# Attention layer of a two-layer kernel: one product for values and row sums, three score places, Q and K stacks loaded by 112 partitions

## The chip, the cores and the metric

The kernel runs on one core of a Trainium2 chip. The metric is the device time of one execution in microseconds. A profile is one execution taken by the hardware profiler; its span runs from the first to the last instruction.

## The reference, cut to what matters

The program has two layers, each with an adaptive layer norm ahead of each of its two parts, over 8 batches of 256 tokens with 512 features. Layer 0 is a selective scan and a gated feed-forward net; the change leaves it as it is. Layer 1 is causal attention with 32 heads of 16 features and rotary positions, and a gated feed-forward net:

```python
q, k, v = (proj(wq), proj(wk), proj(wv))        # (B, 32, 256, 16)
q = _apply_rope(q, sin, cos)
k = _apply_rope(k, sin, cos)
scores = jnp.einsum('bnth,bnsh->bnts', q, k) * (1.0 / math.sqrt(h))
scores = jnp.where(causal, scores, -jnp.inf)
attn = jax.nn.softmax(scores, axis=-1)
out = jnp.einsum('bnts,bnsh->bnth', attn, v)
```

All is fp32. Products with weights are done as three products of a high and a low part (`split3`).

## The kernel before

`layer1` runs one program per engine, and all five walk the same list of steps, `body`, each doing its own part of a step. One call of `body` holds three batches at once: attention of batch b, the projection and the net of batch b-1 (`p`), and the norm, Q and K of batch b+1 (`n`). The order is written out by hand; each engine works its list in order, and SP issues all DMAs in order too. Batches 1 to 5 run in a loop.

**Scores.** The 32 heads are 16 pairs. `scores(b, g)` (lines 1591 to 1610) writes the scores of pair g to one half of the four-bank tile `bank`, and DVE takes the row maxima (line 1514) before pair g+2 may overwrite it. The maxima of all pairs are transposed, split in two parts and sent by DMA (step "shift", line 1397) into rows of the Q stack, so that the second score product already has the maximum subtracted.

**Weights and values.** Then come eight units u of two pairs each. `weigh(b, u)` (1612 to 1632) writes the transposed scores of pairs 2u and 2u+1 to the two halves of `bank`, ACT exponentiates each into `PT` (line 1477), and `values(b, u-1)` (1634 to 1652) multiplies with the values. For each four heads there are two products: `num_of`, in tile `pv`, with the values beside zeros, and `den_of`, in tile `tp`, with a constant matrix `heads` of ones and zeros, which gives the row sums. Four matmuls of 32 output rows run in the four column groups of the array. Two units (`half` 0 and 1) add up in the same place, so a divide belongs to two units.

**Divide.** Step "divide" i (i = 0 to 3, behind u = 3, 5, 7 and at the end): DVE takes the reciprocal of the row sums and multiplies (1530, 1532), ACT rounds the result to the high part (1481), POOL forms the low part (1413). In DVE's list stand beside the divides: "stats" of the batch after next at u = 3 and its "norm1" (line 271) at u = 5. Behind divide 3 comes the next batch: scores 0 and 1, "v" 0 (the value projection, which overwrites `pv` and so waits for divide 3), scores 2 and 3, "v" 1. Step "proj" of the batch waits for the low parts and comes after scores 5.

**Q and K.** ACT and DVE turn Q and K (`front_vector`, `front_scalar`) into a high and a low part, of 512 rows each, and step "split" (line 170) writes each part of two tiles to DRAM scratch. Step "stack" (line 184) reads them back as two stacks `Qs` and `Ks`: for each of two parities 48 rows, which are the 16 features three times (high, high, low and high, low, high), interleaved by three. A half stack (8 pairs) is 12 DMAs of 16 partitions with 8 KB each; rows 48, 49, 112 and 113 of `Qs` hold the maxima, and the same rows of `Ks` ones.

Of the kernel before, what the change touches and what calls it, by code (L numbers as in the profile page):

```python
# [15 lines left out]
P = 128  # L16
# [48 lines left out]
def wait(eng, signal, b, k):  # L65

    eng.wait_ge(signal.sem, signal.at(b, k))
# [8 lines left out]
def program(nc, io, out):  # L76
# [7 lines left out]
        "qk": scratch("s_qk", (2, 2, D, T)),  # L84
# [10 lines left out]
class Front:  # L95


    def __init__(self, nc, ctx, shared):
# [10 lines left out]
        self.cs = sb("cs", [P, 2, 2, T])  # L109
# [4 lines left out]
        self.heads = sb("heads", [P, 3 * HD])  # L114
# [24 lines left out]
        self.rp_out = [S(f"rp_out{j}", 16 * KT) for j in range(2)]  # L139
        self.half_in = [S(f"half_in{j}", 16 * 12) for j in range(2)]  # L140
# [9 lines left out]


# [5 lines left out]
def front_sync(sp, scr, fr, step, b, i):  # L157
# [6 lines left out]
    elif step == "split":  # L164
        s = i % 2
        w, m = i // 2, i % 2
        wait(sp, fr.rph_ready, b, i + 1)
        wait(sp, fr.rpl_ready, b, i + 1)
        for j, t in enumerate((fr.rph, fr.rpl)):
            sp.dma_start(scr["qk"][w, j].rearrange("(f m p) t -> m p f t", f=2, p=P)[m],  # L170
                         t[:, s].bitcast(F32)).then_inc(fr.rp_out[s].sem, 16)
    elif step == "stack":
        for s in range(2):
            wait(sp, fr.rp_out[s], b, 64)
        before(sp, fr.sT_ps, b, (i + 1) * (HP // 2))
        gs = slice(i * (HP // 2), (i + 1) * (HP // 2))
        cols = slice(i * (HP // 2) * T, (i + 1) * (HP // 2) * T)
# [27 lines left out]
def front_gpsimd(pool, fr, step, b, i):  # L205
# [6 lines left out]
    elif step == "ones":  # L212
        pool.memset(fr.Ks.bitcast(F32), 1.0)
    elif step == "features":
        remainder(pool, fr, fr.hh, fr.hl, fr.hf_ready, fr.h_ready, b)
    elif step == "sin":
        s = i % 2
        wait(pool, fr.sin_ready, b, i + 1)
        pool.tensor_tensor(fr.raw[:, s], fr.raw[:, s], fr.cs[:, i % 2, 0].unsqueeze(1).broadcast_to([P, 2, T]),  # L219
# [3 lines left out]
def front_scalar(act, fr, step, b, i):  # L223
# [16 lines left out]
    elif step == "turn":  # L240
        s = i % 2

        if i >= 2:
            wait(act, fr.rp_out[s], b, 32)
        else:
            before(act, fr.rp_out[s], b, 64)
# [6 lines left out]
def front_vector(dve, fr, step, b, i):  # L253
# [20 lines left out]
    elif step == "sin":  # L274
        wait(dve, fr.raw_ready, b, i + 1)
        dve.tensor_tensor(fr.xsin[:, s], fr.raw[:, s], fr.cs[:, i % 2, 1].unsqueeze(1).broadcast_to([P, 2, T]),
# [70 lines left out]
def layer0(nc, io, scr, w0, flag, front):  # L347


    with ExitStack() as ctx:  # L350
# [568 lines left out]
        with nc.Block() as block:  # L919
# [59 lines left out]
            def _(pool):  # L979
# [5 lines left out]
                for j, value in enumerate((1.0, 0.0, 1.0)):  # L985
                    pool.memset(front.heads[:, j * HD:(j + 1) * HD], value).then_inc(set_up.sem, 1)
                pool.wait_ge(set_up.sem, 7)
# [5 lines left out]
            def _(act):  # L993
# [10 lines left out]
                act.wait_ge(set_up.sem, 7)  # L1004
# [192 lines left out]
def layer1(nc, io, scr, out, w0, front):  # L1197


    with ExitStack() as ctx:  # L1200
# [15 lines left out]
        identb, maskb, b12, heads = front.identb, front.maskb, front.b12, front.heads  # L1216
# [15 lines left out]
        fh = front.xo[:, 0].rearrange("p (s t) -> p s t", s=2)  # L1232
# [6 lines left out]
        num_of, den_of = (lambda k, t=t: t[:, k % 2, (k // 2) * T:(k // 2 + 1) * T] for t in (pv, tp))  # L1239
# [17 lines left out]
        att_ready = S("att_ready", 2 * KT)  # L1257
# [152 lines left out]
        def _(pool):  # L1410
# [4 lines left out]
            def part(step, b, i):  # L1415
# [26 lines left out]
        def _(act):  # L1442
            def inner_high(b, i):
# [5 lines left out]
            def part(step, b, i):  # L1449
# [20 lines left out]
                elif step == "weigh":  # L1470
                    for g in (2 * i, 2 * i + 1):
# [5 lines left out]
                        act.activation(PT[:, g % PR], bank[:, 2 * (g % 2):2 * (g % 2) + 2, 0:3 * P], ACT.Exp  # L1477
# [308 lines left out]
```

## Time and profile before

| | us |
|---|---|
| three runs: median (lowest to highest) | 1560.16 (1556.53 to 1569.55) |
| the profiled execution, whole | 1558.03 |
| its span | 1556.2 |
| PE busy, share of the span | 1331.7, 86% |
| DVE busy | 1114.0, 72% |
| ACT busy | 749.7, 48% |
| POOL busy | 216.8, 14% |
| mean granted TensorE clock | 0.946 of full |

The shares are averages over two layers with different limits: layer 0 runs to about 860 us, layer 1 from there to the end. An engine's busy time tells what bounds a stretch only where its idle time is small; the releaser named behind an idle time is the instruction that ended it.

### The profile page before, as it was taken

What the parts mean: (1) busy time and instruction counts of PE and PEld (TensorE: products, weight loads), DVE (VectorE), ACT (ScalarE), POOL (GpSimd) and SP (SyncE); (2) the same over time, 40 slices, a digit from 0 to 9 for tenths busy, and PEclk for the clock granted to TensorE, in tenths of its full rate; (3) what the DMA queues carried; (4) which work ended last, traced back from release to release, by engine and by line L of the source; (5) the groups of instructions that cost most, each with busy time, mean ns of one, the idle gap of its engine ahead of it and who ended that gap; (6) DMA issues with size and microseconds to landing.
All of it is one profiled execution on the core that took longest, in us unless ns stands there. A gap on an engine that the chain in (4) does not pass through costs nothing. (4 is left out here: it accounts for less than half of the span.)

```text
span 1556.2 us, 23773 instructions
## 1 busy us (share of the span) xinstructions
PE 1331.7 (86%) x9154; PEld 996.3 (64%) x9154; DVE 1114.0 (72%) x1035; ACT 749.7 (48%) x1548; POOL 216.8 (14%) x230
## 2 busy tenths in 40 slices
PE   6656798897989889897989769999999999999886
PEld 1244676665767667675767547777676867686665
DVE  3799999999999999999953555555555556454432
ACT  4655666646575664656351343434343343434242
POOL 0000101001010100000120112313131313122112
PEclk9878899999999999999999779999999999999898
DMA  9621211211121121112113552352615161516010
GB/s 367 250 107 55 89 56 68 90 68 38 62 90 55 68 89 68 45 67 96 65 48 102 144 132 68 104 96 76 122 56 135 62 135 61 123 50 137 9 42 21
DMA packets 61592, 140.63 MB, mean 90 GB/s; under 512 B 14240, under 2 KB 31904, under 8 KB 53344
## 3 DMA queue, kind: packets, MB, share of 16 engines
q1 hardware_dynamic: 61536, 139.86, 29.6%
q8 instruction: 38, 0.62, 0.2%
q14 instruction: 18, 0.15, 0.0%
HBM read 113.61 MB, written 25.69 MB: 90 GB/s over the span
## 5 line engine op out<-in xcount | busy, mean ns | idle before, releaser
L754 DVE TENSOR_TENSOR_SCAN l_early<-l_early 128x2048 f32<-128x2048 f32 x64 | 282.8, 4418 | 11.5 <-ACT l_early L608 9.4
L806 PE MATMUL pv<-l_early,fr_ident 128*128 128x256 f32 x1024 | 244.8, 395 | 35.2 <-DVE l_early L763 35.2
L806 PEld LDWEIGHTS pv<-l_early,fr_ident 128*128 128x128 f32 x1024 | 201.6, 199 | 80.8 <-DVE l_early L763 40.3
L608 ACT ACTIVATE l_early<-l_early,l_A 128x255 f32<-128x255 f32 x512 | 210.7, 500 | 49.6 <-DVE l_early L740 35.6
L822 PE MATMUL gu<-l_h2h,w 128*128 128x256 f32 (+1 forms) x704 | 193.8, 312 | 43.3 <-DVE l_hh L780 24.8
L822 PE MATMUL gu<-l_h2l,w 128*128 128x256 f32 (+1 forms) x704 | 178.2, 290 | 0.0
L822 PEld LDWEIGHTS gu<-l_h2h,w 128*128 128x128 f32 (+1 forms) x704 | 137.4, 195 | 57.7 <-DVE l_hh L780 29.0
L832 PE MATMUL op<-w,l_hh 128*128 128x512 f32 (+1 forms) x352 | 164.4, 595 | 8.5 <-DVE l_hh L780 8.5
L1514 DVE TENSOR_REDUCE l_nm<-l_bank 128x6 f32<-128x768 f32 x128 | 118.1, 953 | 72.4 <-PE l_bank L1608 71.5
L763 DVE TENSOR_TENSOR l_early<-l_early,shared 128x2048 f32<-128x2048 f32 x64 | 146.0, 2282 | 0.0
L726 DVE TENSOR_TENSOR l_early<-l_early,shared 128x2048 f32<-128x2048 f32 x64 | 145.3, 2271 | 0.0
L822 PEld LDWEIGHTS gu<-l_h2l,w 128*128 128x128 f32 (+1 forms) x704 | 138.0, 196 | 5.3 <-issue 4.8
L1477 ACT ACTIVATE shared<-l_bank 128x768 f32<-128x768 f32 x128 | 96.8, 808 | 73.6 <-PE l_bank L1630 73.5
L588 POOL TENSOR_TENSOR l_rs<-l_ve,fr_mhalf 128x2 f32<-128x2 f32 x16 | 30.6, 1912 | 646.4 <-ACT l_ve L620 646.4
L1530 DVE RECIPROCAL fr_xo<-tp 128x256 f32<-128x256 f32 x32 | 56.2, 1756 | 71.6 <-PE tp L1649 71.6
L832 PEld LDWEIGHTS op<-w,l_hh 128*128 128x128 f32 (+1 forms) x352 | 62.4, 191 | 61.7 <-issue 48.0
L290 PE MATMUL l_bank<-w 128*128 128x256 f32 x256 | 77.4, 302 | 9.9 <-DVE l_nm L1514 7.9
L1413 POOL TENSOR_TENSOR w<-fr_xo,w 128x256 fp32r<-128x256 f32 x64 | 47.5, 745 | 230.3 <-ACT w L1481 139.2
L290 PE MATMUL pv<-fr_hh,fr_late 128*128 128x256 f32 x256 | 75.7, 296 | 0.8 <-DVE shared L1537 0.8
L291 PE MATMUL l_bank<-w 128*128 128x256 f32 x256 | 75.3, 294 | 0.0
L292 PE MATMUL l_bank<-w,l_wl 128*128 128x256 f32 x256 | 75.0, 293 | 0.0
L239 ACT COPY shared<-pv 128x512 f32<-128x512 f32 x32 | 18.8, 588 | 116.4 <-PE pv L292 100.3
(191 smaller groups left out, 2641.1 us busy)
## 6 DMA issues: line engine op xcount, KB each, us to landing
shared<-s_bc SPq DMA_DIRECT2D x32, 1024.0 KB, 6.1
fr_late<-s_qk SPq DMA_DIRECT2D x192, 128.0 KB, 4.4
shared<-in_wmod SPq DMA_DIRECT2D x4, 2048.0 KB, 13.1
l_early<-in_w SPq DMA_DIRECT2D x8, 1024.0 KB, 13.4
s_qk<-shared SPq DMA_DIRECT2D x32, 256.0 KB, 2.2
s_qk<-fr_rpl SPq DMA_DIRECT2D x32, 256.0 KB, 2.4
shared<-in_w SPq DMA_DIRECT2D x14, 512.0 KB, 4.5
shared<-s_rows SPq DMA_DIRECT2D x24, 256.0 KB, 5.0
```

Of the source, the lines that this page charges most:

```text
L290: pe.matmul(out_, a_h, b_h, start=first, stop=False)
L291: pe.matmul(out_, a_h, b_l, start=False, stop=False)
L292: return pe.matmul(out_, a_l, b_h, start=False, stop=last)
L608: ins = act.activation(dA[:, s, n, 1:T], dt[:, k, 1:T], ACT.Exp, scale=A[:, k, h * NH + n:h * NH + n + 1])
L726: dve.tensor_tensor(w[:, s], dtx[:, k].unsqueeze(1).broadcast_to([P, NH, T]), Bb[:, h], ALU.mult).then_inc(b_ready.sem, 1)
L754: dve.tensor_tensor_scan(ws, dA[:, i % DR].rearrange("p n t -> p (n t)"), ws, 0.0, ALU.mult, ALU.add).then_inc(scanned.sem, 1)
L763: dve.tensor_tensor(w[:, i % WR], w[:, i % WR], Cb[:, i // KT], ALU.mult).then_inc(w_ready.sem, 1)
L806: ins = pe.matmul(ys[:, k], ident[:], w[:, s, n], start=False, stop=(h == HALF - 1 and k % 2 == 1 and n == NH - 1), skip_group_check=True)
L822: ins = pe.matmul(gu[0:r, s, g, :], wk, hk, start=(k == 0 and part_ is h2h), stop=last)
L832: ins = pe.matmul(op[:, t, :], hh[0:r, s, t * P:(t + 1) * P], w0f[0:r, a:a + D], start=(m == 0), stop=(m == MI - 1))
L1477: act.activation(PT[:, g % PR], bank[:, 2 * (g % 2):2 * (g % 2) + 2, 0:3 * P], ACT.Exp).then_inc(exp_ready.sem, 1)
L1514: dve.tensor_reduce(nm[:, :, :, i].rearrange("p c r -> p r c"), bank[:, 2 * (i % 2):2 * (i % 2) + 2, 0:3 * P] .rearrange("p r (c n) -> p r ...
```

## The change

Each unit of values does one product in place of two. Its left side is 16 columns of values beside 16 columns of ones, ones first in the second unit of a divide; the two units no longer add up but stand side by side in `pv` (`first_of`, `second_of`), each with 16 rows of values and 16 of row sums. The divide sorts them: with two 0/1 columns `side` ACT and DVE gather the row sums in `fh` and the values in `sums`, a shuffle moves the row sums by 16 partitions, and reciprocal and product follow; POOL now makes the high part as well. `tp` becomes a third place for the weights' scores. The scratch of Q and K holds the stack as it is read, 112 rows a pitch of 17 KB apart, so that a half stack is two DMAs of 112 partitions; each split writes six blocks in place of two, and the host permutes the columns of the projections to suit.

```diff
-        "qk": scratch("s_qk", (2, 2, D, T)),
+        "qk": scratch("s_qk", (2, QKR, HP + 1, T)),      # QKR = 64 + 3 * HD
...
     elif step == "split":
...
-        for j, t in enumerate((fr.rph, fr.rpl)):
-            sp.dma_start(scr["qk"][w, j].rearrange("(f m p) t -> m p f t", f=2, p=P)[m],
-                         t[:, s].bitcast(F32)).then_inc(fr.rp_out[s].sem, 16)
+        for j in range(3):
+            t = fr.rpl if j == (2, 1)[w] else fr.rph
+            row = 64 * par + HD * j
+            for f in range(2):
+                sp.dma_start(scr["qk"][w, row + 8 * f:row + 8 * f + 8, 0:HP], t[:, s, f].bitcast(F32)
+                             ).then_inc(fr.rp_out[s].sem, 16)
+    elif step == "ones":
+        sp.wait_ge(fr.ones_ready.sem, 1)
+        for w in range(2):
+            sp.dma_start(scr["qk"][w, 3 * HD:64, 0:HP], fr.Ks[3 * HD:64].bitcast(F32)).then_inc(fr.pad_out.sem, 16)
     elif step == "stack":
...
         for w in range(2):
-            stack = (fr.Qs, fr.Ks)[w]
-            for par in range(2):
-                for j in range(3):
-                    rows = slice(64 * par + j, 64 * par + 3 * HD, 3)
-                    part_ = (j == 2, j == 1)[w]
-                    sp.dma_start(stack[rows, gs].bitcast(F32).rearrange("d g t -> d (g t)"),
-                                 scr["qk"][w, int(part_)].rearrange("(d r g) t -> r d (g t)", r=2, d=HD)[par][:, cols]
-                                 ).then_inc(fr.half_in[i].sem, 16)
+            sp.dma_start((fr.Qs, fr.Ks)[w][0:QKR, gs].bitcast(F32), scr["qk"][w, :, gs]
+                         ).then_inc(fr.half_in[i].sem, 16)
...
-        num_of, den_of = (lambda k, t=t: t[:, k % 2, (k // 2) * T:(k // 2 + 1) * T] for t in (pv, tp))
+        first_of, second_of = (lambda k, h=h: pv[:, k % 2, h * T:(h + 1) * T] for h in range(2))
+        def slot(g):
+            return (bank[:, 0:2], bank[:, 2:4], tp[:])[(g + 2) % 3]
...
-                    pool.memset(V[:, :, :, HD:2 * HD], 0.0).then_inc(v_zero.sem, 1)
+                    pool.memset(V[:, :, :, HD:2 * HD], 1.0).then_inc(v_zero.sem, 1)
                 elif step == "divide":                                        # GpSimd
+                    wait(pool, att_ready, b, 5 * i + 5)
+                    pool.tensor_tensor(ath[:, i], fh[:, i % 2], one[:].broadcast_to([P, T]), ALU.mult
+                                       ).then_inc(ath_ready.sem, 1)
                     low(atl[:, i], fh[:, i % 2], ath[:, i], atl_ready, ath_ready, b, i + 1)
...
                 elif step == "divide":                                        # ScalarE
-                    wait(act, att_ready, b, 2 * i + 2)
-                    act.copy(ath[:, i], fh[:, i % 2]).then_inc(ath_ready.sem, 1)
+                    wait(act, pv_done, b, 2 * i + 2)
+                    if i >= 2:
+                        wait(act, atl_ready, b, i - 1)
...
+                    act.activation(fh[:, i % 2], second_of(i), ACT.Copy, scale=side[:, 0:1]).then_inc(part_ready.sem, 1)
+                    act.activation(sums[:, i % 2], second_of(i), ACT.Copy, scale=side[:, 1:2]).then_inc(part_ready.sem, 1)
...
                 elif step == "divide":                                        # VectorE
-                    wait(dve, pv_done, b, 2 * i + 2)
-                    if i >= 2:
-                        wait(dve, atl_ready, b, i - 1)
-                    dve.reciprocal(fh[:, i % 2], den_of(i)).then_inc(att_ready.sem, 1)
-                    wait(dve, att_ready, b, 2 * i + 1)
-                    dve.tensor_tensor(fh[:, i % 2], num_of(i), fh[:, i % 2], ALU.mult).then_inc(att_ready.sem, 1)
+                    s = i % 2
+                    wait(dve, part_ready, b, 2 * i + 2)
+                    dve.scalar_tensor_tensor(fh[:, s], first_of(i), side[:, 1:2], fh[:, s], ALU.mult, ALU.add
+                                             ).then_inc(att_ready.sem, 1)
+                    wait(dve, att_ready, b, 5 * i + 1)
+                    dve.scalar_tensor_tensor(sums[:, s], first_of(i), side[:, 0:1], sums[:, s], ALU.mult, ALU.add
+                                             ).then_inc(att_ready.sem, 1)
+                    dve.stream_shuffle(fh[:, s], fh[:, s], [(j + HD) % 32 for j in range(32)]
+                                       ).then_inc(att_ready.sem, 1)
+                    wait(dve, att_ready, b, 5 * i + 3)
+                    dve.reciprocal(fh[:, s], fh[:, s]).then_inc(att_ready.sem, 1)
+                    wait(dve, att_ready, b, 5 * i + 4)
+                    dve.tensor_tensor(fh[:, s], sums[:, s], fh[:, s], ALU.mult).then_inc(att_ready.sem, 1)
...
@@ weigh (TensorE) @@
-                o = lambda g, r: bank[:, 2 * (g % 2) + r, :]
+                o = lambda g, r: slot(g)[:, r, :]
                 for g in pairs:
-                    if g >= 2:
-                        wait(pe, exp_ready, b, g - 1)
-                    else:
-                        before(pe, fh_ready, b, 2 * (g + 1))
+                    if g >= 3:
+                        wait(pe, exp_ready, b, g - 2)
+                    elif g > 0:
+                        before(pe, fh_ready, b, 2 * g)
@@ values (TensorE) @@
-                    for of in (num_of, den_of):
-                        for j in range(KT):
-                            left = V[:, s, KT * k + j, vs] if of is num_of else heads[:, vs]
-                            ins = pe.matmul(of(k)[32 * j:32 * j + 32, ts], left, PT[:, (2 * u + j // 2) % PR, j % 2, cs_],
-                                            start=(half == 0 and s == 0), stop=(half == 1 and s == 1),
-                                            skip_group_check=True)
+                    for j in range(KT):
+                        ins = pe.matmul((first_of, second_of)[half](k)[32 * j:32 * j + 32, ts], V[:, s, KT * k + j, vs],
+                                        PT[:, (2 * u + j // 2) % PR, j % 2, cs_], start=(s == 0), stop=(s == 1),
+                                        skip_group_check=True)
@@ v (TensorE) @@
-                        before(pe, att_ready, b, 2 * KT)
+                        before(pe, att_ready, b, 5 * (KT - 1) + 2)
```

## Rows read from the trace of the kernel before

**Rows 1.** Busy time by stretch: start:end, length, PE, PEld, DVE, ACT, POOL, PEclk, DMA, GB/s.

```profile
1067.00:1148.00 81.00, 76.12 (x732) 58.62 (x731) 44.00 (x65) 32.94 (x59) 22.06 (x25) 1.00 0.40 95
1165.50:1184.00 18.50, 18.47 (x329) 12.35 (x329) 10.13 (x14) 10.97 (x17) 3.23 (x5) 1.00 0.70 189
```

**Rows 2.** Timeline of PE, batch 3: start, us, engine, line, operation [idle before <-releaser].

```profile
1166.95 0.61 PE L1587 MATMUL l_bank<-fr_identb,fr_maskb 128*128 128x256 bf16 x4
...
1168.10 0.64 PE L1649 MATMUL pv<-shared 128*32 128x256 f32 x8
1168.55 0.62 PE L1649 MATMUL tp<-shared,fr_heads 128*32 128x256 f32 x8
...
1169.54 0.61 PE L1587 MATMUL l_bank<-fr_identb,fr_maskb 128*128 128x256 bf16 x4
...
1183.99 0.39 PE L1587 MATMUL l_bank<-fr_maskb,fr_identb 128*128 128x256 bf16 x2
...
1186.49 0.50 PE L290 MATMUL pv<-w,fr_hh 128*128 128x512 f32 x1 [0.93 <-DVE fr_xo L1532]
...
1189.38 0.39 PE L1587 MATMUL l_bank<-fr_maskb,fr_identb 128*128 128x256 bf16 x2
```

**Rows 3.** Timeline of ACT, batch 3.

```profile
1168.05 1.51 ACT L1477 ACTIVATE shared<-l_bank 128x768 f32<-128x768 f32 x2 [1.53 <-PE l_bank L1630]
1170.65 1.51 ACT L1477 ACTIVATE shared<-l_bank 128x768 f32<-128x768 f32 x2 [1.08 <-PE l_bank L1630]
...
1194.91 0.56 ACT L193 ACTIVATE fr_hf<-tp,fr_colA 128x256 f32<-128x256 f32 x1 [0.31 <-PE tp L299]
1195.38 0.56 ACT L193 ACTIVATE fr_hh<-tp,fr_colA 128x256 fp32r<-128x256 f32 x1
```

**Rows 4.** Timeline of DVE, batch 3.

```profile
1155.22 0.48 DVE L1559 SCALAR_TENSOR_TENSOR fr_xo<-l_bank,fr_b,fr_xo 128x256 f32<-128x256 f32 x1 [1.12 <-ACT fr_xo L1493]
1155.62 1.22 DVE L284 SCALAR_TENSOR_TENSOR fr_rpl<-shared 128x512 fp32r<-128x512 f32 x1
...
1171.46 0.42 DVE L1532 TENSOR_TENSOR fr_xo<-pv,fr_xo 128x256 f32<-128x256 f32 x1
1171.81 1.00 DVE L271 TENSOR_SCALAR fr_xa<-fr_xa,fr_mv,fr_rs 128x512 f32<-128x512 f32 x2
...
1184.21 1.76 DVE L1530 RECIPROCAL fr_xo<-tp 128x256 f32<-128x256 f32 x1 [1.89 <-PE tp L1649]
1186.01 0.43 DVE L1532 TENSOR_TENSOR fr_xo<-pv,fr_xo 128x256 f32<-128x256 f32 x1
1186.55 1.82 DVE L1514 TENSOR_REDUCE l_nm<-l_bank 128x6 f32<-128x768 f32 x2
```

**Rows 5.** Timeline of POOL, batch 3.

```profile
1182.87 0.74 POOL L1413 TENSOR_TENSOR w<-fr_xo,w 128x256 fp32r<-128x256 f32 x1 [4.45 <-ACT w L1481]
```

**Rows 6.** Timeline of the DMA issues on SP, batch 3.

```profile
1170.79 17.84 SPq L184 DMA_DIRECT2D fr_late<-s_qk  x24
```

**Rows 7.** The same, batch 0.

```profile
904.16 0.47 SPq L170 DMA_DIRECT2D s_qk<-fr_rpl  x1
904.68 2.45 SPq L1397 DMA_DIRECT2D fr_late<-shared  x4
```

**Rows 8.** Timeline of PE: four waits, in batches 0, 6 and 7.

```profile
908.73 1.03 PE L1587 MATMUL l_bank<-fr_identb,fr_maskb 128*128 128x256 bf16 x4 [4.99 <-DMA fr_late<-shared]
...
928.70 1.31 PE L1587 MATMUL l_bank<-fr_identb,fr_maskb 128*128 128x256 bf16 x4 [4.33 <-ACT shared L1477]
...
1431.19 0.39 PE L1587 MATMUL l_bank<-fr_maskb,fr_identb 128*128 128x256 bf16 x2 [1.53 <-DMA fr_late<-s_qk]
...
1511.37 0.79 PE L290 MATMUL pv<-w 128*128 128x512 f32 x1 [3.57 <-POOL w L1413]
```

**Rows 9.** Busy time by stretch, as rows 1, behind the last two of these waits.

```profile
1432.40:1435.70 3.30, 3.30 (x11) 2.52 (x12) 1.57 (x2) 0.00 (x0) 0.73 (x1) 0.51 0.99 161
...
1511.40:1517.70 6.30, 6.30 (x15) 4.95 (x16) 0.00 (x0) 0.00 (x0) 0.00 (x0) 0.51 0.00 0
```

More of the change, by code:

```diff
@@ L138, in __init__ @@
         self.xa_in, self.colA_in = S("xa_in", 16), S("colA_in", 16)
-        self.rp_out = [S(f"rp_out{j}", 16 * KT) for j in range(2)]
-        self.half_in = [S(f"half_in{j}", 16 * 12) for j in range(2)]
+        self.rp_out = [S(f"rp_out{j}", 16 * 12) for j in range(2)]
+        self.half_in = [S(f"half_in{j}", 16 * 2) for j in range(2)]
+        self.ones_ready, self.pad_out = S("ones_ready", 0), S("pad_out", 0)
         self.bn_done, self.var_ready = S("bn_done", TT), S("var_ready", 1)
@@ L243, in front_scalar @@
         if i >= 2:
-            wait(act, fr.rp_out[s], b, 32)
+            wait(act, fr.rp_out[s], b, 96)
         else:
-            before(act, fr.rp_out[s], b, 64)
+            before(act, fr.rp_out[s], b, 192)
             if isinstance(b, int) and b == 0:
@@ L984, in _ @@
                 pool.memset(front.one[:], 1.0).then_inc(set_up.sem, 1)
-                for j, value in enumerate((1.0, 0.0, 1.0)):
-                    pool.memset(front.heads[:, j * HD:(j + 1) * HD], value).then_inc(set_up.sem, 1)
-                pool.wait_ge(set_up.sem, 7)
+                pool.wait_ge(set_up.sem, 4)
                 part("stats1", 0, 0)
@@ L1230, in layer1 @@
         colB = sb("colB", [P, 24])
-        fh = front.xo[:, 0].rearrange("p (s t) -> p s t", s=2)
+        fh, sums = (front.xo[:, j].rearrange("p (s t) -> p s t", s=2) for j in range(2))
+        side = sb("side", [P, 2])
         fhh, fhl = (piece(12)[:, j * 2 * T:(j + 1) * 2 * T].rearrange("p (s t) -> p s t", s=2) for j in range(2))
@@ L1503, in _ @@
         def _(dve):
+            for j in range(2):
+                dve.tensor_reduce(side[:, j:j + 1], ident[:].rearrange("p (q r) -> p q r", r=2 * HD)[:, :, j * HD:(j + 1) * HD],
+                                  AX.XY, ALU.add).then_inc(side_ready.sem, 1)
+            dve.wait_ge(side_ready.sem, 2)
             def part(step, b, i):
@@ L1594, in scores @@
                 if g % (HP // 2) == 0:
-                    wait(pe, half_in[g // (HP // 2)], b, 16 * 12)
+                    wait(pe, half_in[g // (HP // 2)], b, 16 * 2)
                 if g >= 2:
@@ L1598, in scores @@
                 else:
-                    before(pe, exp_ready, b, HP - 1 + g)
+                    before(pe, exp_ready, b, HP - 2 + g)
                 o = lambda r: bank[:, 2 * (g % 2) + r, :]
@@ L1640, in values @@
                 if half == 0 and k >= 2:
-                    wait(pe, att_ready, b, 2 * (k - 1))
+                    wait(pe, att_ready, b, 5 * (k - 2) + 2)
                 wait(pe, exp_ready, b, 2 * u + 2)
@@ L1753 @@
     theta = 1.0 / 10000.0 ** (np.arange(0, HD, 2, dtype=np.float32) / np.float32(HD))
-    feature = np.arange(2)[None, :, None] * (P // H) + (np.arange(P) // H)[:, None, None]
+    feature = (np.arange(P) // HP)[:, None]
     angle = (theta[feature] * np.arange(T, dtype=np.float32)).astype(np.float32)
-    cs = f(np.stack([np.cos(angle), np.sin(angle)], 2).astype(np.float32))
+    cs = f(np.stack([np.cos(angle), np.sin(angle)], 1).astype(np.float32))
     mask = np.where(np.arange(P)[None, :] > np.arange(P)[:, None], -1e30, 0).astype(np.float32)
```

34 lines of the change are left out of this document (19 added, 15 removed).

## The prediction

> **What bounds the kernel now.** I read the busy time by stretch first: a middle batch of layer 1 takes 81.0 us, of which TensorE is busy 76.1, and in the stretch of weights and values it has no gap at all [rows 1]. So layer 1 (batches 0 to 7, from 860 us on) is TensorE's, and the change lies wholly in it. The timeline of TensorE in batch 3 then shows the unit of that stretch: weights of one u from 1166.95 to 1168.10 (1.15 us), values from there to 1169.54 (1.44 us), eight times, and behind it three marks: scores 0 and 1 at 1183.99, "v" 0 at 1186.49 after 0.93 us of waiting for VectorE's divide, scores 2 at 1189.38 [rows 2]. Then the timelines of ACT and DVE beside it, because the change moves work onto both [rows 3, 4].
>
> **Part 1, the product.** The den_of product goes: from 1168.10 to 1168.55 the 256-column half, and about half as much (0.22) for the 128-column half: a unit falls from 2.59 to 1.94 us [rows 2]. I take 0.65 x 8 = 5.2 us per batch; the same in 8 batches is 41 us, if nothing else ends later.
>
> **Part 2, three score places.** An exponential pair starts 1.1 us after its unit's first matmul and ends 1.51 us later, 2.6 us in all [rows 2, 3]. At 1.94 us per unit the two old places would make the second diagonal of a unit wait some 0.5 us for the exponential before; with three, it needs one that ends at +1.9 us and asks for it at +2.2. So this part gains nothing by itself and keeps part 1's 0.65. Values 7 still waits for its own exponentials: unit 7 starts at 1176.00 (1166.30, one unit's saving before 1166.95, plus 5 x 1.94), values 7 at 1178.7 rather than 1177.9 (2.7 us behind unit 7's start), and the end of values moves from 1183.99 to 1179.5, 4.5 us instead of 5.2. tp is now a score place, but its next user comes after values 7, which has waited for all exponentials: nothing.
>
> **Part 3, the divide.** This is the term that decides. Before, it costs DVE a reciprocal (1.80 start to start) and a product (0.35 when the next stands ready) [rows 4], 2.15 us. Now there are five steps: first scalar_tensor_tensor 0.48 and 0.04 for the wait on itself (0.52), the second 0.40 to the next start, shuffle, reciprocal 1.80, product 0.35 [rows 4]. The shuffle is in no row. Bounds: nothing (a step cannot give time back, and no row shows DVE doing two at once) and 0.92 (two passes of the 0.42 that a plain two-input pass of 256 columns takes, each with its wait); I take the one pass, 0.46, as the nearest row. Sum 3.53 us per divide, 1.4 more than before.
> A page bears on this one: the Trainium skill, "VectorE: DVE Perf Modes", section "The perf-mode tier table", lists the shuffle in its slow form alone, 2400 ns for 2048 columns against 2293 for a two-input fp32 operation. Its estimate would be 0.11 us more per divide, 0.4 per batch; no row of before shows a shuffle.
> On ACT the divide is now two activations from PSUM, 0.47 start to start by the nearest row, behind the exponentials of u = 3, 5 and 7 [rows 3]. ACT has 1.94 - 1.39 = 0.55 us free per unit, so the 0.94 delays the next pair by 0.35 us, which the third place takes up: nothing on TensorE. POOL gets one more pass of 0.74 beside its 0.74 [rows 5]; only proj, over 6 us later, and the second next divide wait for it.
> Now the queue of DVE. The parts of divide 0 are ready at 1171.8 (unit 3 starts at 1168.24, +2.5 for its exponentials, +0.94 and a hop). From there DVE does not stop: divide 0, norm1 (0.86), divides 1, 2, 3. The second step of divide 3, which "v" 0 waits for, ends at 1171.8 + 3 x 3.53 + 0.86 + 1.0 = 1184.25. "v" 0 starts at 1184.35 instead of 1186.49: **of 5.2 us saved, 2.1 are left**. Before it, TensorE has finished scores 0 and 1 at 1181.0 and stands 3.35 us. Behind divide 3 the maxima of scores 0 wait too: DVE is free at 1186.8, the first maximum is out at 1187.75, scores 2 could start at 1187.85, 1.5 us before 1189.38.
>
> **Part 4, the clock.** A wait of 3.57 us in batch 7 is followed by 6.3 us at a granted clock of 0.51, TensorE fully busy [rows 8, 9]: that is the 1.2 GHz level, and 6.3 us at it do the work of 3.2. The wait of 1.53 us in batch 6 is followed by half clock too, 3.3 us of it, which cost 1.6 [rows 8, 9]. The waits of 0.93 us before "v" 0 in the middle batches are not. The new wait of 3.35 us lies beside the first of these in every batch, so I charge it with 1.7 to 3.2 us, 2.3 in the middle: "v" 0 then ends when the maxima are long out, and the batch gains 2.14 - 2.3 = -0.2 us. The page "TensorE: Matmul & The Clock Gate" of the Trainium skill, section "Why this matters for your kernels", says that such idle gaps between bursts are to be avoided, as the clock is then halved; the trace agrees with 0.51 behind the 3.57 us.
>
> **Part 5, the stacks.** 24 issues, 17.84 us of SP per batch, become 4 [rows 6], and the writes go from 8 to 24 issues. The bytes rise (1.83 instead of 1.57 MB per half stack, 0.77 instead of 0.51 MB per split). A half stack asked for at 1169.5 and moved at the 189 GB/s of that stretch [rows 1] is in at about 1179.2, before scores 0; were it 2 us later, the wait for "v" 0 would cover it. Pitch of 17 KB: its worth lies inside that cover, so nothing. The split's four more issues at 0.47 delay what stands behind them on SP by 1.9 us: the shift rows. In middle batches TensorE shows no wait for them; in batch 0 it already waits for them 4.99 us at 908.73 [rows 7, 8], so 1.9 us are lost there. The side sums, the padding rows and the fills are outside any wait.
>
> **Sum.** Batches 1 to 5: 5 x -0.2 = -1. Batch 0: the 4.33 us wait at 928.70, of ACT behind the old divide [rows 8], goes, since ACT no longer waits for DVE; less 1.9, and about 0.6 more back from the later stand before "v": +3 with a clock loss like before. Batch 6 has no norm1 and loses a DMA wait of 1.53 with its clock loss: +2. Batch 7 ends in the chain divide 3, POOL, proj. It has no norm1, DVE stands 0.3 us twice for the parts, and ends divide 3 at 1186.6 in batch 3's times against 1186.44; two POOL passes (1.48) take the place of a cast and one: with both, about -0.7. Together 3 us: the profiled execution of 1558.0 us becomes 1555; it stands 2.1 below the median of 1560.16 us, and with half of that back I say **1556 us**.
>
> **Rivals.**
> (a) TensorE keeps its clock through the wait, or loses it briefly. Then batches 1 to 5 gain 1.5 each, batch 0 4.4, batch 6 3.5, batch 7 -0.7: 15 us, 1543 to 1545. For it: in the middle batches the 1.3 us waits before inner 0 mostly leave the clock at 1.00 [rows 1]. Against: rows 8, 9. Chance 0.16.
> (b) DVE is not in the way: the divides take at most 2.65 us each, so that "v" 0 comes as soon as scores 0 and 1 are done. Then 4.4 us per batch, 35 in all: 1525. Against: the reciprocal alone is 1.76. Chance 0.07.
> (c) Slower: VectorE and POOL, which now has two passes beside every divide, get in each other's way. The row shows it: a 0.68 us pass of line 284 took 1.22 beside POOL's work [rows 4]. With 0.6 more per divide, 3 x 0.6 = 1.8 us come on top before "v" 0; the batch goes from -0.2 to some -2.7, batch 7 to -3: with batch 0 about 18 us, 1576. It decides from the point where divide time and clock loss together eat the 2.1 us, which is nearly reached. Chance 0.14.
> (d) The wide loads do not come faster than 24 small ones, or the third place is not used: 5 us to either side of 1558. Chance 0.05.
> My forecast has 0.58 with its own range of 1549 to 1565.
>
> **Range and chances.** The ends of the shuffle (0.46 less or more, three times ahead of "v" 0) move a batch by 1.4 us either way. Range 1540 to 1573, which takes in (a) and most of (c). About 1% (15.6 us) is what runs from 1556.5 to 1569.6 can tell from no change. Faster than 1544.6: all of (b), half of (a), a little of the forecast, 0.22; slower than 1575.8: half of (c) and a tail, 0.12; within: 0.66.
>
> **What would show it.** Values on TensorE 0.79 us per unit and units 1.94 apart; the DVE timeline without a gap from the first divide step to the maxima of scores 0; a wait of 3 to 4 us before "v" 0, put down to DVE's second step; granted clock near 0.5 somewhere in the 8 us behind it, in most batches; period of a middle batch near 81 us. The forecast is wrong if DVE has gaps in that stretch, if a divide takes under 3.2 or over 3.9 us, or if the clock stays at 1.00 behind the wait.

## The result: slightly slower, with the middle batches as long as before

| | before | after |
|---|---|---|
| median of 20 runs each (lowest to highest), us | 1560.76 (1556.53 to 1569.55) | 1568.07 (1560.78 to 1574.67) |
| profiled execution, its span | 1558.03, 1556.2 | 1564.19, 1562.4 |
| PE busy in the span | 1331.7 | 1311.5 |
| DVE busy | 1114.0 | 1156.9 |
| mean granted clock | 0.946 | 0.929 |

The ratio is 1.0049 with an interval of 1.0037 to 1.0061: slower, where a small gain was forecast. It is within 1%, and inside the range of 1540 to 1573, but 12 us above the forecast, and on the other side of no change. The median lies 3.9 us above the profiled execution, and all that follows on stages is read from one profile of each kernel.

**The unit is what was forecast.** The timeline of TensorE in batch 3 after (start us, busy us, engine, line, operation, tiles and shapes, in brackets the idle time before and what ended it):

```profile
1178.23 0.62 PE L1614 MATMUL l_bank<-fr_identb,fr_maskb 128*128 128x256 bf16 x4
...
1179.39 0.86 PE L1674 MATMUL pv<-shared 128*32 128x256 f32 x16
1180.18 0.39 PE L1614 MATMUL tp<-fr_identb,fr_maskb 128*128 128x256 bf16 x2
...
1189.00 0.45 PE L1614 MATMUL l_bank<-fr_maskb,fr_identb 128*128 128x256 bf16 x2 [3.33 <-DMA fr_late<-s_qk]
...
1191.37 0.79 PE L294 MATMUL pv<-w,fr_hh 128*128 128x512 f32 x1
1191.96 0.63 PE L295 MATMUL pv<-w,fr_hh 128*128 128x512 f32 x1
1192.39 0.63 PE L296 MATMUL pv<-w,fr_late 128*128 128x512 f32 x1
```

Weights start at 1178.23 and again at 1180.18: 1.95 us per unit instead of 2.59 [rows 2], of which values are 0.79. But behind values 7 stands a wait that the forecast did not have. Scores 0 of the next batch is held 3.33 us by a DMA, the half stack. The wait is there behind the values of each batch from 1 on: 3.72, 2.41, 3.33, 2.97 and 2.90 us in batches 1 to 5, 5.00 in batch 6. Before, only two of these six waits showed over 1 us in the profile, 1.36 and 1.53 (the second is in [rows 8]). The forecast had put its wait 1.5 us further on, before "v" 0; that one shows no idle time here.

**The clock falls behind the DMA wait.** Busy time by stretch around it (length; busy PE, PEld, DVE, ACT, POOL with counts; granted clock; DMA share; GB/s):

```profile
1185.60:1189.00 3.40, 0.07 (x4) 0.01 (x1) 3.30 (x7) 0.84 (x2) 1.34 (x2) 1.00 0.98 248
1189.00:1191.40 2.40, 2.40 (x13) 1.27 (x13) 2.30 (x7) 0.00 (x0) 1.34 (x2) 0.54 1.02 256
1191.40:1196.00 4.60, 4.60 (x13) 3.63 (x12) 3.55 (x4) 0.00 (x0) 1.34 (x2) 0.50 0.55 142
```

During the wait TensorE does nothing and the DMA engines are full, at 248 GB/s. Then TensorE is busy without a break for 7 us, at a granted clock of 0.50 to 0.54, the 1.2 GHz level: "v" 0's matmuls follow each other every 0.43 us (0.23 at full clock, as in the timeline of the last experiment, from 1180.61 to 1180.84). That is 3.5 us lost behind a wait of 3.3.

**VectorE is as late as forecast.** Its timeline in the same stretch:

```profile
1177.74 0.48 DVE L1549 SCALAR_TENSOR_TENSOR fr_xo<-pv,l_side,fr_xo 128x256 f32<-128x256 f32 x1 [3.41 <-ACT fr_xo L1498]
1178.26 0.48 DVE L1552 SCALAR_TENSOR_TENSOR fr_xo<-pv,l_side,fr_xo 128x256 f32<-128x256 f32 x1
1178.67 0.01 DVE L1554 LOAD_MASK_SELECT fr_xo<-fr_xo  x1
1178.67 0.45 DVE L1554 STREAM_SHUFFLE fr_xo<-fr_xo 128x256 f32<-128x256 f32 x1
1179.16 1.75 DVE L1557 RECIPROCAL fr_xo<-fr_xo 128x256 f32<-128x256 f32 x1
1180.94 0.43 DVE L1559 TENSOR_TENSOR fr_xo<-fr_xo 128x256 f32<-128x256 f32 x1
1181.29 1.29 DVE L275 TENSOR_SCALAR fr_xa<-fr_xa,fr_mv,fr_rs 128x512 f32<-128x512 f32 x2
...
1186.03 0.48 DVE L1549 SCALAR_TENSOR_TENSOR fr_xo<-pv,l_side,fr_xo 128x256 f32<-128x256 f32 x1
...
1189.55 0.48 DVE L1549 SCALAR_TENSOR_TENSOR fr_xo<-pv,l_side,fr_xo 128x256 f32<-128x256 f32 x1
1190.07 0.48 DVE L1552 SCALAR_TENSOR_TENSOR fr_xo<-pv,l_side,fr_xo 128x256 f32<-128x256 f32 x1
...
1193.29 0.96 DVE L1536 TENSOR_REDUCE l_nm<-l_bank 128x6 f32<-128x768 f32 x1
```

A divide takes 3.52 us from its first step to the next divide's (1186.03 to 1189.55; forecast 3.53), the shuffle starts 0.49 before the reciprocal (forecast 0.46), and there is no gap from the first divide to the maxima. The step that "v" 0 needs ends at 1190.55. At full clock and without the DMA wait scores 0 and 1 would be done by 1187.2, so VectorE's wait of some 3.4 us stands right behind the DMA's, hidden by it. Two causes cover one another: removing one uncovers the other.

**Why the half stack is late.** The timeline of SP's queue (issue start, time of the issues):

```profile
1172.98 0.43 SPq L1412 DMA_DIRECT2D out<-shared  x1
1173.61 0.38 SPq L1396 DMA_DIRECT2D shared<-s_x  x1
1174.19 0.65 SPq L1397 DMA_DIRECT2D l_colB<-s_cols  x1
1175.04 0.34 SPq L1398 DMA_DIRECT2D shared<-s_rows  x1
...
1176.17 8.04 SPq L189 DMA_DIRECT2D fr_late<-s_qk  x4
```

The profile's page of after gives the sizes: `out` and `s_x` 512 KB each, `s_rows` 256 KB twice, `fr_late<-s_qk` 896 KB for each of two transfers of a half stack, 10.0 us from issue to landing in the median. So 1.5 MB were asked for just ahead of the 1.8 MB of the half stack: 3.4 MB together. From the first issue until scores 0 may start the DMA engines moved at 249 GB/s:

```profile
1173.00:1189.00 16.00, 12.07 (x181) 7.45 (x181) 12.27 (x24) 11.88 (x20) 3.88 (x6) 1.00 0.92 249
```

At that rate 3.4 MB take 13.7 us, to 1186.7. In the 16.0 us 4.0 MB moved; the other 0.6 MB fit the second half stack, whose two issues (the last of the four in that row) went out at 1183.44, beside the first. The chain of waits of this stretch says the same in one piece:

```profile
1176.55 12.33 DMA fr_late<-s_qk
...
1189.00 0.45 PE l_bank L1614 x2
```

**The balance.** The five middle batches from shift to shift (from the subtraction of that step on VectorE in batch 1 to the one in batch 6), before, then after (columns as above):

```profile
985.65:1393.95 408.30, 383.49 (x3653) 296.44 (x3653) 220.11 (x322) 164.67 (x295) 110.27 (x125) 0.99 0.38 93
```

```profile
991.55:1400.55 409.00, 369.92 (x3013) 283.04 (x3013) 246.85 (x401) 172.44 (x315) 123.29 (x145) 0.95 0.39 112
```

TensorE has 640 matmuls fewer and is busy 13.6 us less, and idle 14.3 us more (39.1 instead of 24.8): 0.7 us longer in all. Read in steps of 1 us, it was busy at half clock for about 35 us after and 7 before; half of the difference, 14 us, is lost work. So the product saved about 27.6 us (13.6 + 14, an estimate from these readings), against the forecast's 5 x 5.2 = 26; the clock took one half of it and the waits the other.

The rest of the 6.2 us between the profiles lies before the first shift row is written. The last write of layer 0's x leaves at 858.13 before and 860.93 after (2.8 us); over all the profiles below it lies anywhere from 858.1 to 863.0, whatever the kernel. From there to the first shift it is 46.1 us before and 49.0 after (3.0). Batch 0 took 81.45 and 81.59, batch 6 0.4 less, the rest is equal: in batch 7 TensorE's wait for the low parts of divide 3 grew from 3.57 us [rows 8] to 8.53, by about as much as the shorter values saved.

### The profile page after: what moved, and what is told of

It reads as the page before. It is cut to its first block, busy times and chain, and to the rows that moved or that the text cites. A ratio compares the mean times of both kernels' runs of the same rounds, so it can differ in the third digit from the quotient of the medians.

```text
span 1562.4 us, 21966 instructions
## 1 busy us (share of the span) xinstructions
PE 1311.5 (84%) x8130; PEld 975.5 (62%) x8130; DVE 1156.9 (74%) x1165; ACT 762.1 (49%) x1580; POOL 237.1 (15%) x259
## 4 chain that ended last, share of the span: by engine, by line
DVE 34%; PE 27%; issue 15%; ACT 8%; DMA 4%; POOL 4%; SPq 2%; DVEq 0%; ACTq 0%; POOLq 0%
DVE l_early L758 10%; DVE l_early L730 7%; DVE l_early L767 5%; PE pv L294 5%; PE pv L295 4%; PE pv L296 4%; DMA fr_late<-s_qk 4%; PE l_bank L1614 2%; POOL shared L223 2%; DVE l_sg L780 2%; PE op L836 1%; PE gu L826 1%; ACT l_early L612 1%; PE l_bank L1632 1%; PE l_bank L294 1%
## 5 line engine op out<-in xcount | busy, mean ns | idle before, releaser
L810 PE MATMUL pv<-l_early,fr_ident 128*128 128x256 f32 x1024 | 250.8, 401 | 31.4 <-DVE l_early L767 31.4
L810 PEld LDWEIGHTS pv<-l_early,fr_ident 128*128 128x128 f32 x1024 | 205.0, 203 | 79.2 <-DVE l_early L767 36.9
L1614 PE MATMUL l_bank<-fr_maskb,fr_identb 128*128 128x256 bf16 x256 | 54.1, 296 | 36.3 <-DMA fr_late<-s_qk 27.3
L1489 ACT ACTIVATE shared<-l_bank 128x768 f32<-128x768 f32 x80 | 63.4, 814 | 20.2 <-PE l_bank L1657 20.2
L295 PE MATMUL pv<-fr_late 128*128 128x256 f32 x256 | 72.6, 284 | 0.0
```

The lines of the kernel that those rows point to most:

```text
L295: pe.matmul(out_, a_h, b_l, start=False, stop=False)
L810: ins = pe.matmul(ys[:, k], ident[:], w[:, s, n], start=False, stop=(h == HALF - 1 and k % 2 == 1 and n == NH - 1), skip_group_check=True)
L1614: pe.matmul(o[:, 0:4 * P].rearrange("p (c n) -> p c n", c=2)[:, :, 0:P], left[:], right[:].unsqueeze(1).broadcast_to([P, 2, P]), start=Tru ...
```

## The experiments

The theory after this reading: (1) the loss is at the start of layer 1 and in batch 0, from the wider splits, and the gain of the middle batches is eaten by the DMA wait, VectorE's chain and the clock. The rivals: (2) the new product itself is the slower part, through VectorE; (3) it is the pitch of 17 KB; (4) the DMA wait is the one cause. The expectations, written ahead of each run, have letters of their own: W is the writes and loads of Q and K, D the divide's time on VectorE with the clock, C the clock that falls behind the waits. Ratios are against the kernel before, measured beside each; two runs are best compared by their ratios, and "behind after" compares with 1.0049.

**The product without the stacks.** The change, with `split`, `stack`, `s_qk` and the rest of the stacks' side as before.

```diff
-        "qk": scratch("s_qk", (2, QKR, HP + 1, T)),
+        "qk": scratch("s_qk", (2, 2, D, T)),
...
-        for j in range(3):
+        for j, t in enumerate((fr.rph, fr.rpl)):
...
```

> The change without its stacks: split, stack, scratch and column order are those of the kernel before; product, score places and divide are those of the kernel after. Theory W (the writes and loads of Q and K are what makes the changed kernel slow: 24 issues of 0.61 us where the kernel before has 8, a first stack asked for 8.5 us later at the start of layer 1, and half stacks that land after TensorE asks for them): the time falls from 1568 to 1556 to 1560 us, the start of layer 1 is as before, scores 0 wait for no DMA in the middle batches and TensorE stands 3.3 us before v 0 for DVE's second divide step instead, with the clock at half behind it. Theory D (the divide's DVE time and the clock are the loss): 1565 us or more, since all of that is still in.

1561.08 us, 1.0009 (0.9995 to 1.0023), between what the two theories said. The product alone gives nothing either: against theory W's expectation scores 0 waits 1.6 to 5.0 us for the old half stack in the middle batches, and half clock follows (33 us of it in all). The 24 issues of 128 KB stand behind the same `out` and loads. Nor is the start of layer 1 as before: from the last write of x to the first shift it is 48.5 us, against 46.1 before and 49.0 after. Scores 0 comes in time here, but ACT's high part of `w` now waits for the sums of `side` and starts 1.6 us behind that write instead of 1.2; "v" 0 waits 1.22 us for the low part behind it (before: 0.31), and all of its 12 matmuls follow at half clock, where before the clock came back after 6. In after, the late stack hides this. Batch 0 takes 77.33 us, 4.1 less than before.

**The stacks without the product.** The kernel before, with the other half of the diff.

```diff
+        "qk": scratch("s_qk", (2, QKR, HP + 1, T)),
...
+            sp.dma_start((fr.Qs, fr.Ks)[w][0:QKR, gs].bitcast(F32), scr["qk"][w, :, gs]
+                         ).then_inc(fr.half_in[i].sem, 16)
```

> The stacks alone: the kernel before with split, stack, scratch of 17 KB pitch and column order of the kernel after; values and row sums are two products, two score places, old divide. Theory W: slower than before by 3 to 8 us (1564 to 1569), 3 of them before batch 0's weights. Theory D: within 2 us of 1560.8.

1565.99 us, 1.0039 (1.0022 to 1.0056). The two parts add up: 0.09% and 0.39% against 0.49% for the whole. Its middle batches show no DMA wait over 1 us and take 409.32 us for five (408.30 before): there values end later by all that the product would save, and the half stack is in. It loses at the start: scores 0 of batch 0 waits 6.59 us for its stack and the second score product 8.31 for the shift rows, against 4.39 and 4.99 before; to the first shift it is 48.9 us, and batch 0 takes 85.09 us. Rival 2 falls as the cause of the slowdown: VectorE's longer divide is not in this kernel at all, and the kernel that has it alone is not slower beyond its interval.

**A pitch of 16 KB.**

```diff
-        "qk": scratch("s_qk", (2, QKR, HP + 1, T)),
+        "qk": scratch("s_qk", (2, QKR, HP, T)),
```

> The changed kernel with Q and K rows 16 KB apart in the scratch instead of 17. If rows at a power of two share a part of the memory, a half stack takes longer than 10.0 us to land and scores 0 wait over 3 us more per batch: 1580 to 1600 us. If the pitch does not matter: 1568 us as the changed kernel, half stacks landing in 10 us.

1564.18 us, 1.0025 (1.0012 to 1.0038), some 4 us faster than with 17 KB, which neither of the two expectations had. The queue of SP at the start of layer 1, first after, then this kernel:

```profile
844.27 1.20 SPq L175 DMA_DIRECT2D s_qk<-shared  x2
845.51 1.18 SPq L175 DMA_DIRECT2D s_qk<-fr_rpl  x2
846.74 2.48 SPq L175 DMA_DIRECT2D s_qk<-shared  x4
...
855.84 0.81 SPq L189 DMA_DIRECT2D fr_late<-s_qk  x2
```

```profile
843.75 0.80 SPq L175 DMA_DIRECT2D s_qk<-shared  x2
844.60 0.95 SPq L175 DMA_DIRECT2D s_qk<-fr_rpl  x2
845.59 1.92 SPq L175 DMA_DIRECT2D s_qk<-shared  x4
...
850.92 0.79 SPq L189 DMA_DIRECT2D fr_late<-s_qk  x2
```

A split issue takes 0.61 us with 17 KB and 0.46 with 16 (4.86 and 3.67 for the eight shown), and the first stack goes out at 855.84 and 850.92, against 847.31 before. Reading may gain a little from 17 KB: a transfer of a stack lands 10.0 us after its issue with it and 10.7 without, the DMA waits ahead of scores 0 in the middle batches sum to 15.3 and 20.7 us, and these batches take 409.00 and 412.83. One profile of each can't tell this from the spread; the half clock (31 us here) is there with either. So rival 3 holds for about half of the loss, at the start of layer 1 and in batch 0 (81.59 us with 17 KB, 78.63 with 16), and for nothing in the middle batches.

**Two score places.** The third place is left out; the waits on the exponentials are set to suit.

```diff
-            return (bank[:, 0:2], bank[:, 2:4], tp[:])[(g + 2) % 3]
+            return bank[:, 2 * (g % 2):2 * (g % 2) + 2]
```

> The changed kernel with two score places (tp unused by the weights). Units grow from 1.94 to about 2.45 us, so values end 3.5 us later per batch. Theory W and D alike say that this lies under the wait for the stacks and the divide: 1566 to 1570 us. If TensorE's own work set the pace, it would be 1585 or more.

1580.42 us, 1.0125 (1.0102 to 1.0148): 12 us behind after, well over what was expected. The timeline of TensorE:

```profile
1180.01 0.39 PE L1614 MATMUL l_bank<-fr_identb,fr_maskb 128*128 128x256 bf16 x2 [0.31 <-ACT shared L1489]
1182.46 0.39 PE L1614 MATMUL l_bank<-fr_identb,fr_maskb 128*128 128x256 bf16 x2 [0.31 <-ACT shared L1489]
...
1197.57 0.79 PE L294 MATMUL pv<-w,fr_hh 128*128 128x512 f32 x1 [2.93 <-DVE fr_xo L1552]
...
1237.63 0.58 PE L294 MATMUL l_bank<-w 128*128 128x256 f32 x1 [1.32 <-DVE l_nm L1536]
```

A unit takes 2.45 us (1180.01 to 1182.46) instead of 1.95, with a wait for ACT's exponential in each of the later units; values end 2.6 us later in batch 3 (33.9 us behind the shift instead of 31.3). The five middle batches take 427.01 us instead of 409.00, 3.6 more each, which is more than the units add. The waits cover a part of it, as was expected. Scores 0 waits 2.3 us for the half stack in two batches, in three "v" 0 waits 2.0 to 2.9 us for VectorE, as the row at 1197.57 shows, and in batch 3 "v" 0 starts 38.40 us behind the shift, against 37.00 in after: 1.4 us later, where values end 2.6 later. Another 1.5 us is clock in a place that the units do not touch. The net's first product (step inner 0) waits 1.3 us for VectorE in every batch of both kernels; behind it the clock stays at 1.00 in four of five middle batches of after and falls in all five here, to 0.71 over the stretch, so that the transposed maxima come 5.9 us behind that product and not 4.35. Half clock is 46 us here in all.

**The loads behind the stack.** The load of the next projection (1.0 MB) goes behind the first half stack, and the second half stack waits for the first to land. This tells rival 4 from theory 1.

```diff
 elif step == "stack":
+        if i == 1:
+            wait(sp, fr.half_in[0], b, 16 * 2)
...
-                if u == (4 if isinstance(b, int) and b == 0 else 0):
+                if isinstance(b, int) and b == 0 and u == 4:
...
+                    if not (isinstance(b, int) and b == 0):
+                        part("load", b, 0)
```

> The changed kernel with SP's list alone altered: the five small loads of step load stand behind the first half stack instead of ahead of it, and the second half stack is asked for when the first has landed. Same bytes. If the DMA queue is what holds scores 0 (theory W), their wait falls from 3 us to under 1 us in the middle batches; then v 0 waits for DVE's second divide step instead, 1 to 1.5 us after scores 1, and only 0.7 to 1 us per batch comes back: 1562 to 1566 us. If scores 0 wait as before, the bytes and not their order are the matter.

1561.75 us, 1.0005 (0.9995 to 1.0015). The DMA wait is gone; the timeline of TensorE shows what stood behind it:

```profile
1193.20 0.51 PE L296 MATMUL pv<-w,fr_hh 128*128 128x512 f32 x1 [3.43 <-DVE fr_xo L1556]
...
1194.56 0.63 PE L298 MATMUL pv<-w,fr_late 128*128 128x512 f32 x1
1194.98 0.63 PE L296 MATMUL pv<-w,fr_hh 128*128 128x512 f32 x1
```

This is the forecast's own stretch: 3.43 us of waiting for the divide's second step (forecast 3.35), and half clock 1 us later (0.39 us per matmul becomes 0.63). The five middle batches take 409.13 us, no less than after's 409.00: the wait has changed its name and kept its length. So rival 4 falls for the middle batches in the profiles. Yet the median is 6 us under after's, which is nearly all of the slowdown. The two profiled executions took the same time (1564.25 and 1564.19), but this one is the slowest of its kernel's 12 and after's is the second fastest of its 20, so the profiles don't hold the 6 us, and where they lie is not shown. That the order of the loads made the sign, by the timed runs, is not ruled out.

**VectorE relieved.** norm1 two units earlier, and the last product of a divide on POOL.

```diff
 if u == 3:
     do("stats", nn)
+    do("norm1", nn)
     do("stack", n, 0)
-if u == 5:
-    do("norm1", nn)
...
+                    pool.tensor_tensor(fh[:, i % 2], sums[:, i % 2], fh[:, i % 2], ALU.mult).then_inc(prod_ready.sem, 1)
...
-                    dve.tensor_tensor(fh[:, s], sums[:, s], fh[:, s], ALU.mult).then_inc(att_ready.sem, 1)
```

> The changed kernel with less on DVE ahead of v 0: norm1 stands at u = 3 ahead of the first divide, in DVE's idle 3.4 us, and the divide's last product is POOL's. DVE's chain is 0.86 + 3 x 0.35 = 1.9 us shorter. If the half stack alone holds the start of the next batch, nothing comes back: 1566 to 1570 us, with scores 0 waiting for the DMA as before. If DVE alone holds it: 1.9 us per batch, 1553 to 1557 us.

1571.63 us, 1.0067 (1.0043 to 1.009). Nothing comes back while the DMA stands in front: scores 0 waits 3.1 to 4.7 us for it, 3.91 in batch 3. The time is a little over the 1566 to 1570 us expected for this case.

**Both.** With the old stacks (the first experiment's kernel with loads last and VectorE relieved), and with the new ones.

> The product, places and divide of the change with the stacks of the kernel before, the loads behind the first half stack, norm1 early and the last product on POOL. If DMA and DVE hold the batch in turn and the clock falls in the wait that is left, taking both away at once gives more than the sum of each: the wait before v 0 is under 2 us, the granted clock stays at 1.00 in most middle batches, 2 to 3.8 us per batch come back: 1535 to 1550 us. If the clock falls all the same: 1552 to 1558.

1552.05 us, 0.9934 (0.9914 to 0.9954): what was expected if the clock falls all the same.

> The whole change with both reliefs (order of the loads, second half stack held, norm1 early, last product on POOL). Middle batches as in the kernel with the old stacks or better, the start of layer 1 3 us later and batch 0 3 us later: 1538 to 1556 us.

1561.63 us, 1.0003 (0.9987 to 1.0018), over the 1538 to 1556 that were expected. With the old stacks both reliefs together give 9 us on the 1561.08 of the first experiment; neither was run alone there. With the new stacks VectorE's relief adds nothing to the 1561.75 of the loads' order alone. So the timed runs do not show that both together give more than the sum of each; the traces show that each alone leaves a wait of over 3 us near the same place. What is left is a wait of about 2 us, for the half stack in the one and for VectorE in the other (2.39), and as much half clock as in after, 39 and 36 us in the middle batches. Some of it now stands behind the wait of 1.3 us ahead of inner 0 too, in three and in four of the five batches; before the change that happened in two, in after in one.

**The wait filled.** If the clock is what the waits cost, then useless work in their place should be faster than none. In after, 13 matmuls of 512 columns into a free tile stand ahead of scores 0; their result is used by nothing.

```diff
+            def fill(n):
+                for _ in range(n):
+                    pe.matmul(tp[:, 0, :], high[0][:, 0:P], high[0][:, 0:D], start=True, stop=True)
...
+                if g == 0 and not (isinstance(b, int) and b == 0):
+                    before(pe, exp_ready, b, HP)
+                    fill(13)
```

> The changed kernel with 13 useless matmuls of 512 columns (0.23 us each, 3.0 us) on TensorE between the last values of a batch and scores 0 of the next, into tp, which nobody reads. They stand in the wait of 2.4 to 5.0 us for the half stack. Theory C (most of what the shorter values save is lost to the granted clock that falls behind that wait: 35.8 us of TensorE work at half clock in the five middle batches, 6.7 before): the clock stays at 1.00 behind most waits, up to 2.9 us per batch come back, 1552 to 1560 us. If the clock loss is not what it costs: 1568 us or, as the filler reaches beyond the wait at times, up to 1573.

1558.07 us, 0.9986 (0.9971 to 1.0001): 10 us faster than after, by added work alone. TensorE's timeline in batch 3:

```profile
1187.24 3.26 PE L1620 MATMUL tp<-fr_late 128*128 128x512 f32 x13
1190.55 0.39 PE L1614 MATMUL l_bank<-fr_maskb,fr_identb 128*128 128x256 bf16 x2
...
1192.27 0.50 PE L294 MATMUL pv<-w,fr_hh 128*128 128x512 f32 x1 [0.15 <-DVE fr_xo L1552]
1192.61 0.39 PE L295 MATMUL pv<-w,fr_hh 128*128 128x512 f32 x1
```

The useless work takes 3.26 us, as long as the wait; scores 0 and "v" 0 behind it run at full speed, and VectorE's step has come meanwhile (0.15). In two other batches of this profile 1.54 and 2.15 us of DMA wait remain behind the fill, with half clock after them: 20 us of it in all against after's 35. The profiled execution took 1562.52 us, 4.4 over its own median, and its middle batches are no shorter (409.86 us): that the fill is worth 10 us rests on the timed runs, and where it gains is seen better in the next pair.

**Filled and relieved.** Ten matmuls ahead of "v" 0 in the kernel with all of the change, eight ahead of scores 0 in the one with the old stacks.

> The kernel with all reliefs and 10 such matmuls (2.3 us) ahead of v 0, in its wait of 2.39 us for DVE. Theory C: 1561.6 minus up to 15 us, 1545 to 1553. Otherwise 1561 to 1565.

1543.42 us, 0.9882 (0.9863 to 0.9901), 18 us under the same kernel without the fill.

> The fastest so far (new product and places, old stacks, reliefs; 1552) with 8 such matmuls (1.85 us) ahead of scores 0, in its wait of 2.1 us for the half stack. Theory C: 39.6 us of work at half clock in its middle batches fall to under 10, 1535 to 1545 us. Otherwise 1552 to 1556.

1537.61 us, 0.9854 (0.9838 to 0.987), the fastest here: 23 us under the kernel before and 14 under the same kernel without the fill (12.5 by the ratios). Its TensorE in batch 3:

```profile
1175.52 0.86 PE L1677 MATMUL pv<-shared 128*32 128x256 f32 x16 [0.67 <-ACT shared L1487]
1176.30 2.14 PE L1616 MATMUL tp<-fr_late 128*128 128x512 f32 x8
1178.51 0.39 PE L1610 MATMUL l_bank<-fr_maskb,fr_identb 128*128 128x256 bf16 x2
...
1180.27 0.50 PE L289 MATMUL pv<-w,fr_hh 128*128 128x512 f32 x1 [0.18 <-DVE fr_xo L1550]
1180.61 0.40 PE L290 MATMUL pv<-w,fr_hh 128*128 128x512 f32 x1
1180.84 0.39 PE L291 MATMUL pv<-w,fr_late 128*128 128x512 f32 x1
```

And its five middle batches from shift to shift, above them the same kernel without the fill:

```profile
989.94:1396.15 406.21, 371.65 (x3013) 285.42 (x3013) 237.00 (x381) 172.26 (x315) 136.33 (x165) 0.95 0.39 94
```

```profile
988.87:1380.63 391.76, 366.39 (x3053) 281.24 (x3053) 237.13 (x382) 172.27 (x315) 136.52 (x165) 1.00 0.40 97
```

With 40 useless matmuls more TensorE is busy 5.3 us less and idle 9.2 us less; half clock falls from 39 us to 3, and a batch from 81.2 to 78.4 us. In this form 3.3 of the product's 5.2 us per batch reach the end.

## Why the prediction was wrong, step by step

- **Product (part 1): right.** 1.95 us per unit against 1.94; 27.6 us in five batches against 26.
- **Three places (part 2): held.** Without the third the forecast had a wait of some 0.5 us per unit; it measured 0.50 (2.45 less 1.95), and 12 us in all. The end of values moved by 4.5 us, as forecast (31.3 us behind the shift instead of 35.8).
- **Divide (part 3): right in its sum and its chain.** 3.52 against 3.53, no gap, 3.43 us of wait against 3.35 once the DMA is out of the way. The Trainium skill's page "VectorE: DVE Perf Modes", section "The perf-mode tier table", lists a shuffle of 2048 columns at 2400 ns and a two-input operation at 2293. The prediction's estimate of 0.11 us more per divide took that difference whole; for 256 columns an eighth of it, 0.01 us, is the estimate by the page's figures. The trace has 0.45 for the shuffle beside 0.42 to 0.48 for the two-input passes, and can't tell so little.
- **Clock (part 4): right in kind, too small.** 2.3 us per batch was forecast; 14 us more in five batches is 2.8 each.
- **Stacks (part 5): the wait that failed.** "A half stack asked for at 1169.5 ... is in at about 1179.2" set 9.7 us from request to landing and left the queue out. It measured 12.8 (1176.17 to 1189.00): `out`, `s_x` and the rows asked for ahead of it and the second half beside it fit the 3 us that were missed; with the loads behind it scores 0 had no DMA wait. "Were it 2 us later, the wait for "v" 0 would cover it" was too simple: the cover works only for what is as late as VectorE, and the wait moved ahead of scores 0 and 1, so that their 1.5 us came behind it and at half clock. The sum of a middle batch came out all the same (0.14 us lost, 0.2 forecast), since the DMA wait is as long as the one for VectorE that it hides. That was luck.
- **Splits and the start of layer 1 (part 5): mis-sized or put at nothing; with the wait above, what made the sign.** The stacks' side is worth 0.39% of the 0.49%, by the run that has it alone, and the pitch about half of the loss. Issues of 0.47 us were taken from the old rows [rows 7]; they took 0.61. "Pitch of 17 KB: ... nothing" measured 4 us of loss. The start of layer 1 had no term at all, though the splits stand ahead of its first stack on SP: 3.0 us. "The side sums ... are outside any wait" failed as well: ACT's first work in layer 1 waits for them, and with the old stacks, where no late stack hides it, the start still loses 2.4 us. In batch 0 the shift wait went from 4.99 to 8.24 us, 3.25 where 1.9 was charged, and the +3 came out at -0.1; the 4.33 us for ACT [rows 8] did go.
- **Batches 6 and 7:** +2 was 0.4, as the DMA wait grew from 1.53 to 5.00 rather than go; -0.7 was 0.
- Rival (c) is refuted: with two POOL passes beside it a divide keeps its 3.52 us. Rival (a) failed: half clock follows the new wait in all five middle batches and in batch 6. Rival (b) failed: a divide takes 3.52 us, not 2.65. Of rival (d) the first half holds: the wide loads do not come sooner, with DMA waits ahead of scores 0 of 14.3 us in the middle batches with the old stacks and 15.3 with the new; its price, 5 us to either side of 1558, is passed.

Together: a forecast gain of 3.3 us, less 3.0 at the start, 3.1 in batch 0 and 1.6 in batch 6, plus 0.3 in the middle and 0.7 in batch 7, is a loss of 3.4. The other 2.8 us between the profiles are layer 0's, and the median stands 3.9 us above the profiled execution, where 1 was forecast. Whether some of layer 0's part belongs to the change, whose first splits run beside layer 0's last steps, stays open: one profile of each kernel can't tell it from the spread.

## What to carry to other kernels

Shortening a stretch on the engine that sets the time moves its end towards everything that was timed for the old length: before counting the gain, list for that new moment each transfer with all that its queue carries in front of it and beside it, and each chain on another engine. Two such waits at one place hide each other, so that removing one of them uncovers the other; an experiment on one alone then says little of either. And where each wait costs its length again in clock, a wait that can't be removed is cheaper filled with useless matmuls than left empty.

## What the runs showed of the hardware

The pitch: writes of the splits with rows 17 KB apart took 0.61 us per issue, with rows 16 KB apart 0.46, while reads in wide transfers landed about equally fast (10.0 and 10.7 us in the median). Busy time by stretch, first after, then with 16 KB:

```profile
844.30:855.80 11.50, 11.50 (x51) 7.17 (x50) 4.69 (x12) 2.31 (x5) 0.89 (x2) 1.00 0.43 138
```

```profile
843.70:850.90 7.20, 7.20 (x41) 5.26 (x41) 3.79 (x10) 1.91 (x4) 0.89 (x2) 1.00 0.65 219
```

From the first split to the first stack the same 1.6 MB move (11.5 x 138 and 7.2 x 219), in 11.5 us or in 7.2, with TensorE fully busy in both.

The clock: a useless 2.14 us of matmuls per batch brought back 14 us over the run, since what stands behind each wait then ran at the 2.4 GHz level. The Trainium skill's page "TensorE: Matmul & The Clock Gate", section "Why this matters for your kernels", warns of idle gaps between bursts. The runs agree, and show the fall behind waits shorter than the page's row warns of: 2.13 us in the relieved kernel, with 0.63 us of busy time per matmul behind it instead of 0.39 (the rows at 1192.39 and 1180.84 show the two values), and 1.3 us ahead of inner 0, in one middle batch of five in after and in all five with two score places.
